# Compressed attention with sixteen seen rows, selection over a round's blocks, and a reordered front of a sparse attention kernel

## The chip, the cores and the metric

The kernel is one program on the 8 cores of one Trainium2 chip. Two cores share one of four sequences: the sparse attention of the whole sequence is done on both, and each core writes the output for its own half. The metric is the device time of the slowest core in microseconds (us).

## The reference, cut to what matters

A sequence has n = 1024 tokens of width 256; there are 8 key heads with 4 query heads each (32), and a head has 8 elements. The layer before the change's reach is a projection; behind it lie a second attention and two dense layers, which the change doesn't touch.

```python
ck = relu(kb @ k_cw1 + k_cb1) @ k_cw2 + k_cb2     # 64 blocks of 16 keys, cv alike
ck = concatenate([mem_ck, ck]); cv = concatenate([mem_cv, cv])
csim = einsum(q, ck) * SCALE                      # block j seen if 16 * (j + 1) - 1 < n
csim = where(cmask, csim, NEG)
c_out = softmax(csim) @ cv
imp = csim[..., 1:].mean(over the 4 heads of a group)
imp = softmax(concatenate([-1000, imp]))[..., 1:]
sel_vals, sel_idx = top_k(imp, 8); fine_gate_mask = sel_vals > 1e-10
f_out = attention over the 8 selected blocks and the token's own block (causal)
s_out = attention over a sliding window of 64 keys
out = gate0 * c_out + gate1 * f_out + gate2 * s_out
```

## The kernel before, in words

The program is a row of blocks with a barrier between them: project_a (0 to 74 us of the profile), attention_a (to 578 us), a dense stage, project_b, attention_b and a last dense stage.

project_a normalises the rows, projects queries and keys and splits each of their values into three bf16 parts. VectorE, ScalarE and GpSimd share this. Queries go to HBM (write_queries, L350, tensor qd, in four parts: i = 0 and 1 hold the queries of rounds 0 to 3, i = 2 and 3 those of rounds 4 to 7), so do the keys (L342, kd). The compressed keys are made last (steps cka to cklo) and loaded into the first 48 rows of Kc (L363); GpSimd loads the compressed values (L639). At the end of the block SyncE waits for these and for the writes.

attention_a does 8 rounds of 4 key heads and 256 queries: round r takes query stretch T = r // 2 and half r % 2 of the key heads (round_of). A round has 4 steps (n), one for each key head; a step has 6 + 4T score banks of 512 columns. The plan counts time in such score banks: STEP_AT is 0, 6, 12, ... and 24, 48, 88 at the starts of rounds 1, 2 and 3, and 384 in all. For each bank TensorE computes scores (scores, through the helper add, L985), ScalarE exponentiates (L1195), GpSimd clears the causal triangles (L1433), and TensorE multiplies by the values.

The maximum of each query is needed ahead of its scores, as it stands in the contraction as rows of Q (rows 112 and 113, split in two). So each round has its maxima computed ahead, through pairs of PSUM banks that VectorE reduces:

- comp (comp_max, L987, 2 groups of 32 matmuls, 64 columns each, reduced at L1263 over 1024 columns) and imp (importance, L1001, the mean over the heads by accumulation, 512 columns, then block_scores, L1287). Contraction rows 48 to 111 hold the seen mask: Kc has a unit matrix there, Qc the mask for this round's queries, 64 rows by 4096, 512 KB, loaded anew in each round (load_seen, L165, DMA line L168).
- The selection (selection, L1299), on VectorE: subtract the maximum, exponent on ScalarE (block_exp, L1197), sum (esum), threshold, 8 x top-8 over 63 columns (L1311), three small steps, 8 x match-and-replace (L1327), sel (L1333). GpSimd adds the own-block bias and writes bf16 (select, L1436, instruction L1444); TensorE turns it (turn_bias, L1057), ScalarE copies it (L1229), and SyncE loads it as 64 rows of Q, four times over (bias_rows, L894). chi and clo split the compressed maximum; it goes the same way (turn max1, comp_max_rows, L901).
- win (4 window maxima, L1269) and fine (6 items in rounds 0 and 1, 16 in rounds 2 and 3, 32 later; L1282). The fine ones need the bias rows. When all are in, split, turn max2 and max_rows (L912) load the maxima, and the round's scores can start.

What sets the order: make_plan (L715) gives every piece of work a due time in score banks, sorts by it, and all engines walk that list in order, each taking its own entries. A piece that isn't ready stops all behind it on its engine. The work ahead of round 0 has negative times and is in the order first, second; round_work (L681) lists the maxima that are interleaved with a round's scores: windows and fine items of round r + 1, compressed maxima and importance of round r + 2, spread over the round, which begins AHEAD = 9 banks early; with_selection (L695) puts selection steps between them. SyncE's DMAs are written out by hand in one order (the loop behind L930), with waits for s_pv, the count of banks used. A small side work in round 1 makes the ternary weights of a dense layer (tabs, tsum, total, tcut0, tcut1; on VectorE the tcut steps are passes over 1280 columns), and rounds 2, 4 and 7 carry parts of the dense layer.

Load order on SyncE at the front of attention_a: window keys 0, seen rows 1, compressed queries 1, bias rows 0, compressed maxima 0, window rows, queries 1 (first half), maxima 0, window keys 1, queries 1 (second half), bias rows 1, compressed maxima 1, seen rows 2, compressed queries 2, window rows 2, a wait for the query writes 2 and 3, the second half of the keys; then in round 0 window keys 2, seen rows 3, compressed queries 3, the ternary weights (1.3 MB), 13 later weights, and behind a wait for 12 used banks the queries of round 2.

## Time and profile before

| what | value |
|---|---|
| median of 3 runs | 835.33 us (835.14 to 836.38) |
| profiled execution | 834.82 us |
| its span, slowest core (3) | 833.1 us |
| spans of all cores | 824.9 to 833.1 us |
| granted clock, core 3 | 0.889 |
| TensorE busy | 637.3 us (76%) |
| VectorE busy | 477.3 us (57%) |
| ScalarE busy | 377.1 us (45%) |
| GpSimd busy | 158.5 us (19%) |
| bytes moved by DMA | 46.45 MB |

How to read it: the shares are means over stages with different limits, so they say little of any one. In rows of the timeline the first number is the start in us from the span's beginning, the second the duration of the group, xN the number of instructions merged, and the bracket the idle time of that engine before it with what ended it. PE is TensorE, PEld its weight loads, DVE VectorE, ACT ScalarE, POOL GpSimd, SP SyncE, SPq the instructions with which SyncE issues DMAs, PEq TensorE's sequencer, here at a block's barrier. The clock is the share of the full TensorE clock, 2.4 GHz, that was granted; 0.50 is 1.2 GHz.

### The profile page before, as it was taken

The page shows a single profiled execution, that of the slowest core. Times are in us where ns is not written, and L with a number is a line of the kernel's source. Part 1 is how long each engine was busy: PE and PEld are TensorE (multiplying, and loading weights), DVE is VectorE, ACT ScalarE, POOL GpSimd, SP SyncE. Part 2 cuts the span into 40 slices and gives each one's busy share as a digit, 9 for nine tenths or more (in the row PEclk, how much of TensorE's full clock was granted, in tenths as well). Part 3 has the DMA queues.
Part 4 walks back from the last instruction along what each step waited for, and adds up shares of the span by engine and source line. Part 5 has one row for each costly group of instructions (what it writes and reads, how often), then busy time and mean ns, then how long its engine had stood idle before and what let it go on. Part 6 is the DMA issues. An engine that isn't in the chain of part 4 may idle for free. (4 is left out here: it accounts for less than half of the span.)

```text
span 833.1 us, 19417 instructions; the slowest of 8 cores (824.9 to 833.1 us)
## 1 busy us (share of the span) xinstructions
PE 637.3 (76%) x6432; PEld 358.7 (43%) x6432; DVE 477.3 (57%) x933; ACT 377.1 (45%) x712; POOL 158.5 (19%) x413
## 2 busy tenths in 40 slices
PE   2962534487679989999899998895634789998767
PEld 2532423354445645556444443452522354453246
DVE  3574843577767588866988772100272877773042
ACT  1232002263365455654666677765132046666611
POOL 0053001222334322332223212323000000000000
PEclk9985556887899999999999999998777789999979
DMA  7588448415252232520220100001902201100000
GB/s 175 128 164 189 104 72 155 118 24 85 36 81 45 30 63 37 89 35 3 46 35 7 30 2 4 2 2 16 173 1 83 62 13 37 53 2 2 1 0 26
DMA packets 54258, 46.45 MB, mean 56 GB/s; under 512 B 11919, under 2 KB 49431, under 8 KB 53523
## 3 DMA queue, kind: packets, MB, share of 16 engines
q1 hardware_dynamic: 54099, 45.18, 27.5%
q8 instruction: 56, 0.92, 0.5%
q14 instruction: 39, 0.32, 0.2%
q0 software_dynamic: 64, 0.03, 0.0%
HBM read 32.86 MB, written 5.77 MB: 46 GB/s over the span
## 5 line engine op out<-in xcount | busy, mean ns | idle before, releaser
L1195 ACT ACTIVATE A_probs<-A_psum 128x512 f32<-128x512 f32 x384 | 215.0, 598 | 151.9 <-PE A_psum L985 149.4
L1282 DVE TENSOR_REDUCE A_max<-A_psum 128x1 f32<-128x768 f32 (+6 forms) x172 | 175.7, 1043 | 46.8 <-PE A_psum L985 46.3
L985 PE MATMUL A_psum<-A_Q,A_K 114*128 114x512 bf16 x288 | 100.0, 387 | 10.8 <-ACT A_probs L1195 9.4
L985 PE MATMUL A_psum<-A_K,A_Q 112*128 112x512 bf16 (+3 forms) x384 | 96.2, 343 | 14.5 <-DVE A_max L1282 11.6
L2486 DVE TENSOR_REDUCE B_max<-B_psum 128x1 f32<-128x512 f32 x128 | 81.0, 684 | 22.6 <-PE B_psum L2334 21.8
L2468 ACT ACTIVATE B_probs<-B_psum 128x512 f32<-128x512 f32 x128 | 72.0, 596 | 43.8 <-PE B_psum L2334 43.3
L985 PE MATMUL A_psum<-A_probs,Vf 128*32 128x256 f32 (+1 forms) x1280 | 79.9, 367 | 2.8 <-ACT A_probs L1195 1.2
L1433 POOL TENSOR_SCALAR_AFFINE_SELECT A_probs<-A_probs 128x256 f32<-128x256 f32 (+1 forms) x96 | 47.6, 498 | 148.3 <-ACT A_probs L1195 125.8
L1269 DVE TENSOR_REDUCE A_max<-A_psum 128x8 f32<-128x1024 f32 x32 | 38.7, 1222 | 34.6 <-PE A_psum L985 33.8
L2334 PE MATMUL B_psum<-B_Kb,B_Q 128*128 128x512 bf16 (+3 forms) x128 | 45.9, 358 | 14.3 <-PEq L1979 11.0
L985 PEld LDWEIGHTS A_psum<-A_K,A_Q 112*128 112x128 bf16 x384 | 30.5, 101 | 51.7 <-issue 40.5
L985 PEld LDWEIGHTS A_psum<-A_probs,Vf 128*32 128x32 f32 x1280 | 35.0, 110 | 38.6 <-issue 25.8
L2334 PE MATMUL B_psum<-B_Q,B_Kb 128*128 128x512 bf16 (+3 forms) x128 | 42.3, 338 | 6.1 <-ACT B_probs L2468 5.1
L985 PE MATMUL A_psum<-A_Kc,A_Qc 112*128 112x64 bf16 x512 | 23.9, 212 | 28.8 <-PEq L295 15.9
L985 PE MATMUL A_psum<-A_causal_q,A_identb 128*128 128x128 bf16 (+2 forms) x216 | 45.0, 244 | 0.0
L985 PE MATMUL A_psum<-A_KW,A_Q 112*64 112x128 bf16 x512 | 26.0, 260 | 21.7 <-DMA A_Q<-qd 12.7
L985 PEld LDWEIGHTS A_psum<-A_Q,A_K 114*128 114x128 bf16 x288 | 25.1, 98 | 38.5 <-issue 30.0
L2334 PE MATMUL B_psum<-B_corners,B_identb 128*128 128x32 bf16 x256 | 36.8, 182 | 0.0
L2391 PE MATMUL B_psum<-B_probs,B_V 128*32 128x512 f32 x256 | 34.1, 604 | 3.4 <-ACT B_probs L2468 3.4
L985 PEld LDWEIGHTS A_psum<-A_Kc,A_Qc 112*128 112x128 bf16 x512 | 22.0, 111 | 32.5 <-issue 31.6
L1362 DVE RECIPROCAL A_weights<-A_out_rows 128x24 f32<-128x24 f32 x32 | 9.4, 294 | 45.4 <-ACT A_out_rows L1214 45.4
L985 PEld LDWEIGHTS A_psum<-A_KW,A_Q 112*64 112x64 bf16 x512 | 20.8, 133 | 28.3 <-issue 28.1
(293 smaller groups left out, 1002.7 us busy)
## 6 DMA issues: line engine op xcount, KB each, us to landing
A_Qc<-in_qc_rows SPq DMA_DIRECT2D x8, 512.0 KB
A_Q<-A_biasT SPq DMA_DIRECT2D x32, 128.0 KB, 4.7
qd<-p_split SPq DMA_DIRECT2D x8, 384.0 KB, 5.6
A_Q<-qd SPq DMA_DIRECT2D x16, 192.0 KB
B_Dk<-in_b_dk SPq DMA_DIRECT2D x8, 384.0 KB
A_Q<-qd SPq DMA_DIRECT2D x16, 128.0 KB
A_Qc<-qd SPq DMA_DIRECT2D x8, 192.0 KB
A_KW<-A_K SPq DMA_DIRECT2D x12, 120.0 KB, 4.8
```

Of the source, the lines that this page charges most:

```text
L985: return nc.tensor.matmul(out, stationary, moving, start=start, stop=True, skip_group_check=True)
L1195: nc.scalar.activation(probs[:, e % NP, :], src, ACT.Exp, scale=SCALE_A).then_inc(s_ar, 1)
L1269: op = nc.vector.reduce_max(mx[:, 0, i].rearrange("p g t -> p t g"), src.rearrange("p (t g k) -> p t g k", t=2, g=GA), AX)
L1282: op = nc.vector.reduce_max(dst, src, AX)
L1362: nc.vector.reciprocal(orc[:, n % 2], och[:, n % 2, :, :, DA]).then_inc(s_rcp, 1)
L1433: nc.gpsimd.affine_select(part, part, pattern=[[0, g], [1, P]], base=0, channel_multiplier=-1, compare_op=ALU.is_ge, fill=0.0).then_inc(s_ ...
L2334: return nc.tensor.matmul(out, stationary, moving, start=start, stop=True, skip_group_check=True)
L2391: last = nc.tensor.matmul(psum[32 * g:32 * g + 32, 5 + u % 2, :], V[p][:, kt, :], probs[:, (GB * kt + g) % NP, :], start=(kt == 0), stop=True,
L2468: nc.scalar.activation(probs[:, k % NP, :], psum[:, 3 + k % 2, :], ACT.Exp, scale=SCALE_B).then_inc(s_p, 1)
L2486: nc.vector.reduce_max(mx[:, kh, g, qt:qt + 1], src, AX).then_inc(s_rf, 1)
```

## The change

1. **Seen mask.** Of the mask only sixteen rows are left (C_MAX = 64, C_ALL = 66 in place of 112 and 114): the same sixteen for each query stretch, so each of the four Qc buffers gets them once (seen_rows). Which blocks they mask now stands in Kc, which has one copy for each of the four stretches; the six loads of compressed keys write all four. The memory key moves from column 63 to column 0, and the memory value is loaded straight into Vc.
2. **Blocks of the round.** blocks_of(r) = 16 * (r // 2 + 1): importance, compressed maxima, exponent, sum, top-8 and replacement run over 16, 32, 48 or 64 columns; the bias rows are as many. Rows of Q beyond them are cleared once by GpSimd in each of the two buffers.
3. **Bias on VectorE.** The last step writes the bf16 bias itself; GpSimd's select is gone.
4. **Plan.** Importance comes ahead of the compressed maxima, these stand first in a round's list (in rounds 0 and -1: behind the windows and half of the fine items), chi and clo come behind the top-8 steps. Ahead of round 0 the second round's importance, compressed maxima and selection stand behind the first split of maxima. The first window of rounds 2 and 3 is due at the start of the round before less 2 banks, in place of 9.
5. **Loads.** Query writes 2 and 3 go behind the block boundary, behind the window rows 2; the waits at the end of project_a go, but one; TensorE waits for the compressed values and the memory values ahead of their first use. The second half of the keys is loaded in round 1, eleven of the thirteen later weights in round 3. Queries 1 are loaded ahead of the window rows.

The core of the diff:

```diff
+C_MAX, C_ALL = 64, 66
...
-        "Kc": m.sb("A_Kc", [P, UA, NBLK], BF16),
+        "Kc": m.sb("A_Kc", [P, QT // 2, UA, NBLK], BF16),
...
+def seen_rows(eng, I, Qc, sem):
+    eng.dma_start(Qc[R_BLK:C_MAX].rearrange("r u g t -> r (u g) t"), I["qc_rows"].bitcast(BF16).unsqueeze(1)
+                  .broadcast_to([C_MAX - R_BLK, SLOTS * GA, SPAN])).then_inc(sem, 16)
...
                 for row, part in enumerate(K_PARTS):
-                    sp.dma_start(A["Kc"][DA * row:DA * row + DA], cks[:, part]).then_inc(A["s_cmp"], 16)
-                write_queries(2)
-                write_queries(3)
+                    sp.dma_start(A["Kc"][DA * row:DA * row + DA].rearrange("r T u n -> r T (u n)"),
+                                 cks[:, part].rearrange("p h n -> p (h n)").unsqueeze(1)
+                                 .broadcast_to([DA, QT // 2, COLS])).then_inc(A["s_cmp"], 16)
                 sp.wait_ge(s_vs, 32)
-                sp.wait_ge(A["s_cmp"], 16 * 6)
-                sp.wait_ge(A["s_vc"], 16 * 2)
-                sp.wait_ge(A["s_qd"][1], 32)
...
+def blocks_of(r):
+    return SPAN // BLK * (r // 2 + 1)
...
     half = len(fine) // 2
+    if r <= 0:
+        return wins + fine[:half] + comps + fine[half:]
+    return comps + wins[:2] + fine[:half] + wins[2:] + fine[half:]
...
-    second = [(1.25, "comp", 1, 0), (1.25, "comp", 1, 1), (1.5, "imp", 1, 0)] + fine
-    second = with_selection(second, 1, 4)
+    second = with_selection([(1, "imp", 1, 0), (1, "comp", 1, 0), (1, "comp", 1, 1)], 1, 0)
-    for _, tag, v, i in first + second:
+    for _, tag, v, i in first + fine + second:
...
+            if (tag, i) == ("win", 0) and r in (1, 2):
+                at = max(at, start - 2)
...
-                sp.wait_ge(A["s_qd"][2], 32)
-                sp.wait_ge(A["s_qd"][3], 32)
-                load_keys(sp, S, A, 1)
+                for i in (2, 3):
+                    write_queries(sp, S, A, i)
...
                     if r == 0:
+                        sp.wait_ge(A["s_qd"][2], 32)
+                        sp.wait_ge(A["s_qd"][3], 32)
                         ternary.load(sp, I)
-                        load_weights(sp, G, I)
+                        load_weights(sp, G, I, 0)
+                    if r == 1:
+                        load_keys(sp, S, A, 1)
+                    if r == 3:
+                        load_weights(sp, G, I, 1)
...
-                                last = add(out[:, col:col + NBLK], Qc[r % NBC][0:R_MAX, u, g, P * t:P * t + P],
-                                           Kc[0:R_MAX, u0 + u, :], col % GRP == 0)
+                                last = add(out[:, col:col + nb], Qc[r % NBC][0:C_MAX, u, g, P * t:P * t + P],
+                                           Kc[0:C_MAX, T, u0 + u, 0:nb], col % GRP == 0)
...
-                        op = nc.vector.tensor_scalar(selb[:], rep[:], 0.0, -NEG, ALU.is_lt, ALU.mult)
+                        op = nc.vector.scalar_tensor_tensor(out=bias[:].rearrange("p (u t) n -> p u (t n)", u=SLOTS),
+                                                            in0=rep[:].rearrange("p (u t) n -> p u (t n)", u=SLOTS), scalar=0.0,
+                                                            in1=own, op0=ALU.is_ge, op1=ALU.mult)
```

## Rows read from the trace of the kernel before

**Rows 1.** cores view: core, span, mean granted TensorE clock

```profile
core 3: 833.1 us, clock 0.889
```

**Rows 2.** busy time by stretch: us, then PE, PEld, DVE, ACT, POOL, clock, DMA

```profile
59.00:75.00 16.00, 0.06 (x3) 0.08 (x3) 6.04 (x10) 4.09 (x6) 8.53 (x11) 0.50 0.90 192
75.00:98.30 23.30, 12.18 (x202) 11.23 (x203) 17.15 (x46) 3.08 (x4) 2.82 (x19) 0.50 0.51 107
...
123.10:167.90 44.80, 22.01 (x296) 14.29 (x295) 21.20 (x50) 10.16 (x19) 8.02 (x23) 0.69 0.68 134
167.90:217.90 50.00, 35.32 (x483) 21.37 (x485) 38.92 (x74) 20.91 (x41) 16.07 (x41) 0.84 0.36 59
217.90:240.00 22.10, 17.77 (x256) 11.13 (x256) 14.30 (x23) 10.09 (x21) 8.21 (x20) 0.80 0.05 6
240.00:405.00 165.00, 154.86 (x1924) 90.32 (x1925) 124.75 (x246) 95.48 (x185) 52.48 (x147) 0.99 0.31 50
```

**Rows 3.** TensorE's waits from 75 to 600 us: total, times, longest

```profile
PE A_psum L985 <- PEq L295: 15.9, 1, 15.9
PE A_psum L1061 <- POOL A_bias L1444: 13.2, 3, 7.0
PE A_psum L985 <- DMA A_Q<-qd: 12.7, 2, 6.6
...
PE A_psum L985 <- DMA A_Qc<-qd: 10.7, 1, 10.7
...
PE A_psum L985 <- DMA A_KW<-A_K: 6.3, 1, 6.3
PE A_psum L985 <- issue: 4.9, 1, 4.9
```

**Rows 4.** timeline, SyncE's queue and GpSimd, end of the projections

```profile
65.04 4.17 SPq L363 DMA_DIRECT2D A_Kc<-p_kres  x6
...
68.16 1.59 POOL L639 DMA_DIRECT2D A_Vc<-c_cv  x2
69.31 3.94 SPq L350 DMA_DIRECT2D qd<-p_split  x4
```

**Rows 5.** timeline, 75 to 101 us: first selection to first fine scores

```profile
74.95 1.87 PE L985 MATMUL A_psum<-A_Kc,A_Qc 112*128 112x64 bf16 x32 [15.94 <-PEq L295]
...
81.63 1.28 ACT L1200 ACT_TABLE_LOAD   x1 [14.70 <-DVE A_imp L1296]
...
89.23 1.25 POOL L1444 TENSOR_TENSOR A_bias<-A_selected,A_own_bias 128x512 bf16<-128x512 f32 x1 [12.95 <-DVE A_selected L1333]
...
92.84 2.71 SPq L898 DMA_DIRECT2D A_Q<-A_biasT  x4
...
98.27 1.04 PE L985 MATMUL A_psum<-A_K,A_Q 112*128 112x256 bf16 x4
```

**Rows 6.** groups by form: DVE's maxima and selection steps

```profile
L1282 DVE TENSOR_REDUCE A_max<-A_psum 128x2 f32<-128x768 f32 x16 | 15.1, 945 | 5.8 <-PE A_psum L985 5.6
L1327 DVE MATCH_REPLACE8 A_rep<-A_top,A_imp 128x63 f32<-128x63 f32 x64 | 12.7, 207 | 0.0
...
L1296 DVE TENSOR_TENSOR A_imp<-A_psum,A_impmax 128x512 f32<-128x512 f32 x8 | 5.5, 692 | 0.8
L1294 DVE TENSOR_REDUCE A_impmax<-A_psum 128x8 f32<-128x512 f32 x8 | 5.5, 692 | 0.8
```

**Rows 7.** timeline, 111 to 130 us: first max split to the first round

```profile
112.75 2.40 SPq L912 DMA_DIRECT2D A_Q<-A_maxT  x4
...
116.32 1.32 SPq L205 DMA_DIRECT2D A_KW<-A_K  x2
...
122.15 1.06 PE L985 MATMUL A_psum<-A_KW,A_Q 112*64 112x128 bf16 x16 [6.30 <-DMA A_KW<-A_K]
...
124.05 4.70 SPq L177 DMA_DIRECT2D A_Qc<-qd  x3
```

**Rows 8.** timeline, TensorE, a group of 32 compressed matmuls at full clock

```profile
274.89 1.10 PE L985 MATMUL A_psum<-A_Kc,A_Qc 112*128 112x64 bf16 x32
```

More of the change, by code:

```diff
@@ L784, in make_plan @@
         plan.append((t + d, tag, 0, 0))
-    return sorted(plan, key=lambda e: e[0])
+    return sorted((e for e in plan if e[1] != "select"), key=lambda e: e[0])
 A_PLAN = make_plan()
@@ L1283, in maxima @@
                     op.then_inc(s_dr, 1)
-                nb = NBLK - 1
                 def block_scores(w):
```

217 lines of the change are left out of this document (118 added, 99 removed).

## The prediction, made before the changed kernel ran

> **What bounds the kernel now.** I read the cores first: the slowest is core 3, and the profiled execution took 834.82 us around its span of 833.1, so 1.7 us lie outside; the median of the three runs, 835.33, stands 0.5 above it [rows 1]. Then the busy time by stretch. The sparse attention runs from 75 to 578 us. From 240 on TensorE is busy 154.9 of 165 us at a clock of 0.99: that part is bound by TensorE, and nothing in this change takes much work from it. Before 240 it is another kernel: no work at all from 59 to 75, 12.2 of 23.3 us from 75 to 98, 22.0 of 44.8 from 123 to 168, at clocks of 0.50 to 0.69, then 35.3 of 50 at 0.84 [rows 2]. So the question is what TensorE waits for there, and the list of its waits says it: the block boundary 15.9, the bias from GpSimd 13.2 in three waits, queries 12.7 in two, compressed queries 10.7, window keys 6.3, and one gap of 4.9 for which the trace names nothing [rows 3]. Together 63.7 us, and nearly every one is touched by the change. A wait removed is a gain only if what stood behind it is ready sooner too, so I follow the chain marker by marker.
>
> **Block boundary.** Before, SyncE issues the six compressed key loads from 65.0 to 69.2, then four query writes up to 73.25, and the block ends after that; GpSimd's last work ends at 69.75 [rows 4]. TensorE starts at 74.95 [rows 5]. The writes of parts 2 and 3 now go behind the block, and the four waits at its end but one go too. From SyncE's last issue, 73.25, to TensorE's start lay 1.7 us; the same behind 69.75 gives 71.5. TensorE itself still waits for the compressed keys, six loads that are now four times as large each (32 KB, eight rows); that landing is not in a row, and lies between the last issue, 69.2, and 74.95, when the block had waited for it. I take 72, near the front as the issue is 2.8 us back: 3.0 us earlier; bounds 1 and 3.5. The memset of 64 rows of Q on GpSimd (once in each block) lies beside work of others: GpSimd is busy 2.8 of 23.3 us there [rows 2].
>
> **First selection.** Before: matmul at 74.95, bias ready on GpSimd at 89.23 + 1.25 = 90.48, so 15.5 us [rows 5]. After, importance goes first, over 16 columns of blocks. A maximum over 512 takes 0.69 and over 768 0.95, so about 1 ns an element and 0.18 fixed [rows 6]: 128 elements 0.31, a compressed maximum of 256 elements 0.44 where it was 1.2. The chain is then: matmuls 1.9; clear, maximum and subtract with their gaps 1.0; table load 1.28 [rows 5] and exponent, 1.7, beside which the two compressed maxima run, which the matmuls feed late, so 0.7 more; sum and threshold 0.6; eight top-8 steps 0.9; the split and three small steps 1.4; eight replacements, 0.21 each for 63 elements [rows 6] and less for 15, 1.2; the last step, which now makes the bias on VectorE, at most the 0.69 of a two-source pass over 512 [rows 6]. Sum 10.1. GpSimd's 1.25 and the hand-over go with it. Gain 5.4; the unknown is the fixed cost of the short steps: bounds 3 and 7. From the bias to the first fine scores it took 7.8 us (turn, copy, four row loads from 92.84, first scores at 98.27 [rows 5]); the loads carry a quarter of the bytes, I take 0.5 off, bounds 0 and 1.5.
>
> **First fine maxima.** From 98.27 to the first row load of the maxima at 112.75 [rows 5, 7] are 14.5 us, with round 1's importance and selection between the six items. The selection now stands behind. An item is six matmuls of 256 columns; four take 1.04 [rows 5], so 1.6, times six 9.6, a last maximum 1.2, split, turn and copy 1.4: 12.2. Gain 2.3, bounds 1 and 3.5. So far 3.0 + 5.4 + 0.5 + 2.3 = 11.2.
>
> **Into round 0.** Before, the maxima loads (2.4 us), then window keys at 116.32, which TensorE waits for until 122.15 [rows 7]. The order on SyncE is kept there, so the window keys' 5.8 us stay, and the stretch moves by the same 11.2. What is new is that round 0's first three scores, the turned bias of round 1 and its selection on VectorE run beside it, instead of ahead or behind. That is the cover for the second selection; if scores ended first, it would cost its own 6 us.
>
> **Compressed queries of round 2**, the wait of 10.7. They are issued at 124.05, behind a 512 KB load of seen rows, with two more such loads and the second half of the keys after them on the same queue. The seen rows are now 128 KB and loaded once for each of the four buffers, and the compressed maxima come 6 score steps later behind the windows and half of the fine items. From the bias of round 1 SyncE has some 8 us of issues to these queries and 7 to 12 us until they are there, against about 14 us of TensorE's work. I take 3 left: gain 7.7, bounds 2 and 10.7.
>
> **The gap of 4.9** falls while the weights are loaded (DMA share 0.68 in its stretch [rows 2]). Nine of the eleven small weight loads move to round 3, but four query writes of 384 KB come in. Gain 0 to 4.9; I take half, 2.4.
>
> **Queries of rounds 2 and 3**, 6.6 and 6.1 us. The windows of these rounds are put 7 score steps later in the plan, behind importance and compressed maxima; at over 1 us a step that hides a load of 6.5 us. But SyncE reaches the first one only behind the four writes, a wait for two of them, and the ternary weights of 1.3 MB. I take 4.6 and 3.1 of the two, bounds 0 and 12.7 together.
>
> **Bias from GpSimd.** Of 13.2 us the first 7.0 is in the first selection's sum; the two others have 6.2, one of them in front of the window keys' wait. I take 2.8, bounds 0 and 4.
>
> **VectorE and TensorE work.** In the 50 us of round 1 VectorE is busy 38.9 [rows 2], so it is next to bind. A round with 32 columns loses two times 0.53 on the compressed maxima, three times 0.35 around importance and some 0.8 on the short steps, and gains 0.3 for the bias. Compressed matmuls of 64 columns follow each other in 1.87/32 = 58 ns at the low clock and 1.10/32 = 34 at the full one [rows 5, 8]. Full credit for the columns would be 64 matmuls times 34 ns times 0.75, 0.5 and 0.25, twice each: 6.5 us; no credit, 0. I take 3.0 for VectorE and TensorE together, bounds 1 and 7. The Trainium skill, TensorE: Matmul & The Clock Gate, section "Wait — 56ns, not 53.3ns?", has a rule that speaks against the column cut: a matmul never follows another in under about 25 ns, however few its columns. No row here has a narrower one to hold against it. By it the cut saves at most 9 of 34 ns, 3.5 us in place of 6.5, and this term would be 2.5, the sum 36.8.
>
> **Clock.** From 168 to 240 TensorE is busy 53.1 us at about 0.83 [rows 2], after gaps of 4 to 7 us. At 0.95 that work would take 6.7 us less. Part of it waits for others anyway: 2.5, bounds 0 and 6.7.
>
> Nothing else moves: fewer contraction rows change no column count; the gate step only moves behind the first selections; the second half of the keys and the later weights, now loaded in rounds 1 and 3, are needed a round or more behind their issue.
>
> **Sum.** 11.2 + 7.7 + 2.4 + 4.6 + 3.1 + 2.8 + 3.0 + 2.5 = 37.3, from 834.82 to 797.5, from the median of 835.33 to 798.0. All low ends give 8 off, all high ends 62, neither likely.
>
> **Rivals.** (a) *The waits come back under other names.* Removed waits turn into VectorE's: round 1's sixteen fine items at 0.95 to 1.2 us, four windows, a selection, and now both halves of the ternary cut in one stretch. The queue keeps its debt, as 1.5 MB of query writes stand in front of round 3's compressed queries. Then only the front (11.2) and half of the 26 behind it come: 24 off, 811. For it: VectorE at 38.9 of 50. Against: it idles 23.6 of 44.8 us in the stretch before [rows 2]. (b) *All of it comes.* No debt in the queue, the gap gone, and the clock up before round 1: 11.2 + 10.7 + 4.9 + 12.7 + 4 + 5 + 5 = 53 off, 782. (c) *Slower.* The clock stays at its low level, 1.2 GHz. It was at 0.50 from 59 to 98 us with TensorE at most half busy [rows 2], and the change thins its work further. Should it stay there for all the work that lay between 168 and 285 us (35.3 at 0.84, 17.8 at 0.80 and 42 at 0.99: 86 us at full clock), that stretch takes 172 us instead of 117, 55 more against the 26 gained by then: near 864. It decides from some 35 us of full-clock work done at half clock. Against it: the clock reached 0.84 with gaps of 6 us in between, and they get fewer. (d) *It does not do what it says*: every landing is simply later by what was gained, because the queue's bytes per us set the pace (192 GB/s at 59 to 75 us [rows 2]); then it stands at 835. Against: from 75 to 98 the DMA share is 0.51, and about 2 MB of bytes go.
>
> **How the numbers follow.** Forecast 0.53 (range of its own 786 to 808), (a) 0.24, (b) 0.15, (c) 0.05, (d) 0.03. The predicted time is the forecast's 798. The range 776 to 820 takes in the forecast, most of (a) and (b), and leaves out (c), (d) and their outer parts, about 0.17. A measurement of this kernel tells 0.2%, 1.7 us, from no change. Faster 0.92, the same 0.03, slower 0.05.
>
> **What would show it.** Right: the attention's first matmul near 72 us; the bias ready near 82; the first score bank near 104 and the first window of round 1 near 111; no wait of over 3 us for compressed queries; TensorE's waits for queries under 5 in sum; no wait for GpSimd's bias; TensorE above 0.9 busy from about 205 on, and its span from there to the end as before. A wrong step would show as the same waits at the same places (queue), as TensorE waiting for VectorE's maxima by over 12 us between rounds 1 and 2 (rival a), or as a clock of 0.5 beyond 150 us (rival c). Groups of 32 compressed matmuls that still take 1.10 us would show the columns bought nothing. If the first matmul is not before 74, the four copies of the keys cost what the writes gave.

## The result, and the profile after

The changed kernel takes 805.48 us, median of 4 runs (802.47 to 805.63), beside 835.86 for the kernel before on the same chip: ratio 0.9631, 95% interval 0.9601 to 0.966, about 30 us faster. The prediction said 798.0 (776 to 820). One of the four runs of the kernel before, at 851.19, was in a slower state of the chip; without it their median is the 835.33 from which the prediction counted. The profiled execution took 805.63 us around a span of 804.1. The cores view and the busy time by stretch of its slowest core, to be held against [rows 1, 2]:

```profile
core 4: 804.1 us, clock 0.887
```

```profile
59.00:75.00 16.00, 1.43 (x48) 1.36 (x48) 4.34 (x10) 3.87 (x5) 8.01 (x7) 0.50 0.63 119
75.00:98.00 23.00, 14.95 (x133) 8.26 (x133) 16.26 (x46) 2.76 (x4) 2.19 (x21) 0.57 0.60 108
...
145.00:190.00 45.00, 35.06 (x449) 19.55 (x441) 35.79 (x69) 19.01 (x37) 14.71 (x40) 0.80 0.31 54
190.00:215.00 25.00, 22.59 (x305) 12.20 (x304) 18.84 (x47) 15.19 (x32) 11.85 (x30) 0.87 0.30 53
215.00:375.00 160.00, 149.45 (x1867) 87.32 (x1868) 119.18 (x232) 90.30 (x175) 46.05 (x134) 0.99 0.23 40
```

The full stretch starts at 215 where it started at 240, and is as full as before (149.5 of 160). The clock in front of it is no higher: 0.80 and 0.87. TensorE's waits from 75 to 600 us, beside [rows 3]:

```profile
PE A_psum L1009 <- DVE A_max L1313: 14.0, 21, 4.2
...
PE A_psum L1009 <- DMA A_KW<-A_K: 5.1, 2, 4.0
...
PE A_psum L1087 <- DVE A_bias L1367: 3.3, 2, 2.1
PE A_psum L1009 <- DMA A_Q<-A_maxT: 3.0, 2, 2.6
```

The query waits (12.7 us), GpSimd's bias (13.2) and the nameless gap (4.9) are gone; in place of GpSimd's bias TensorE waits 3.3 us in two waits for the bias on VectorE. The gap was on some cores only: five of the eight had it (4.9, 2.8, 2.2, 1.3 and 1.0 us), three did not, and on the slowest it ended at 150.3 us, ahead of score step 9. Compressed queries are waited for on five of the eight cores, 1.4 to 4.4 us, where it was 8.6 to 12.2 on all. From the timeline of the front, beside [rows 4, 5, 7]:

```profile
62.96 6.31 SPq L371 DMA_DIRECT2D A_Kc<-p_kres  x6
66.09 1.98 POOL L644 DMA_DIRECT2D A_Vc<-c_cv  x2
73.11 1.80 POOL L1444 MEMSET A_Q<- 64x2048 f32 x1 [5.04 <-POOLq L306]
...
73.51 1.43 PE L1009 MATMUL A_psum<-A_Kc,A_Qc 64*128 64x16 bf16 x48 [17.91 <-PEq L306]
...
80.18 1.92 PE L1009 MATMUL A_psum<-A_KW,A_Q 112*64 112x128 bf16 x32 [3.95 <-DMA A_KW<-A_K]
...
81.40 0.69 DVE L1367 SCALAR_TENSOR_TENSOR A_bias<-A_rep,A_own_bias 128x512 bf16<-128x512 f32 x1
...
84.45 2.58 SPq L913 DMA_DIRECT2D A_Q<-A_biasT  x4
...
87.43 1.01 PE L1009 MATMUL A_psum<-A_K,A_Q 64*128 64x256 bf16 x4 [2.29 <-DMA A_Q<-A_biasT]
...
100.20 3.38 SPq L927 DMA_DIRECT2D A_Q<-A_maxT  x4
...
105.11 1.44 PE L1009 MATMUL A_psum<-A_Q,A_K 114*128 114x512 bf16 x3 [2.55 <-DMA A_Q<-A_maxT]
...
109.94 1.06 PE L1009 MATMUL A_psum<-A_KW,A_Q 112*64 112x128 bf16 x16 [1.10 <-DMA A_KW<-A_K]
```

The bias is ready at 82.09, the first fine scores start at 87.43, the first score bank at 105.11. But the key loads are issued over 6.3 us where it was 4.2, and the attention block begins at 73.11, 5.0 us behind the end of GpSimd's last issue. The view of this load's line tells when its data landed (start of the issues, then the time to the landing):

```profile
L644 POOL DMA_DIRECT2D A_Vc<-c_cv x2: 867/987/1107, 66.1 to 67.2; - x2
DMA to landing us min/median/max: 3.6/4.6/5.5
```

The second of the two loads was issued from 67.2 and landed 5.5 us later, at 72.7; the block began 0.4 us behind that. This 0.4 us is the same on each of the eight cores.

One core's times wander by up to 3 us between executions, so from here on I compare **marks**: the moment at which a given instruction starts, as the median over the eight cores. A score step is one score bank (a round has 24, 40, 56 or 72), and a mark is the compressed score nearest to it.

```
mark (us)                       before   after   lead   lead predicted
first key load issued             65.1    63.7    1.4
first attention matmul            75.0    73.6    1.4      3.0
first bias row load               92.9    84.7    8.2      8.4
first fine scores                 98.1    87.7   10.4      8.9
first maxima row load            112.6   100.3   12.3     11.2
first score bank                 122.3   105.2   17.1     11.2
score step 9                     147.7   123.7   24.0     18.9
score step 51                    235.2   200.5   34.7     37.3
score step 111                                   35.9     37.3
score step 187                                   32.5     37.3
end of the attention             575.1   544.2   30.9     37.3
```

The 11.2 at the first score bank is that of the sum; the prediction's list of signs had this bank near 104, which is a lead of 18. So the lead grows faster in front than the sum had it, grows less from step 9 to 51 (10.7 us against 18.4), and 5 us of it are given back behind step 111, where the prediction had nothing.

### The profile page after: what moved, and what is told of

It reads as the page before. It is cut to its first block and busy times, and to the rows that moved or that the text cites. A ratio compares the mean times of both kernels' runs of the same rounds, so it can differ in the third digit from the quotient of the medians.

```text
span 804.1 us, 19379 instructions; the slowest of 8 cores (795.6 to 804.1 us)
## 1 busy us (share of the span) xinstructions
PE 642.0 (80%) x6414; PEld 353.1 (44%) x6432; DVE 466.1 (58%) x933; ACT 376.9 (47%) x712; POOL 153.8 (19%) x407
## 5 line engine op out<-in xcount | busy, mean ns | idle before, releaser
L1009 PE MATMUL A_psum<-A_Q,A_K 114*128 114x512 bf16 x288 | 101.7, 395 | 10.2 <-ACT A_probs L1225 5.8
L1009 PE MATMUL A_psum<-A_K,A_Q 112*128 112x512 bf16 (+8 forms) x384 | 97.1, 348 | 11.7 <-DVE A_max L1313 8.8
L1009 PE MATMUL A_psum<-A_probs,Vf 128*32 128x256 f32 (+1 forms) x1280 | 82.3, 376 | 3.4 <-ACT A_probs L1225 1.4
L1009 PEld LDWEIGHTS A_psum<-A_K,A_Q 96*128 96x128 bf16 (+3 forms) x384 | 31.3, 103 | 49.8 <-issue 38.6
L2360 PE MATMUL B_psum<-B_Kb,B_Q 128*128 128x512 bf16 (+3 forms) x118 | 42.2, 357 | 13.4 <-PEq L2005 10.0
L2360 PE MATMUL B_psum<-B_Q,B_Kb 128*128 128x512 bf16 (+3 forms) x120 | 40.0, 338 | 6.6 <-ACT B_probs L2494 4.6
L1009 PEld LDWEIGHTS A_psum<-A_Q,A_K 114*128 114x128 bf16 x288 | 25.2, 99 | 39.2 <-issue 29.9
L1009 PE MATMUL A_psum<-A_Kc,A_Qc 64*128 64x16 bf16 (+3 forms) x512 | 17.9, 183 | 24.5 <-PEq L306 17.9
L1485 POOL TENSOR_TENSOR A_weights<-A_weights,GT 128x24 f32<-128x24 f32 x32 | 8.2, 256 | 137.3 <-DVE A_weights L1398 137.3
L1009 PEld LDWEIGHTS A_psum<-A_causal_q,A_identb 128*128 128x128 bf16 x216 | 20.4, 100 | 26.0 <-issue 5.3
L2360 PEld LDWEIGHTS B_psum<-B_Kb,B_Q 128*128 128x128 bf16 x128 | 12.8, 100 | 37.7 <-issue 35.1
```

Of the source, the lines that this page charges most:

```text
L1009: return nc.tensor.matmul(out, stationary, moving, start=start, stop=True, skip_group_check=True)
L1485: nc.gpsimd.tensor_tensor(orc[:, z], orc[:, z], gate, ALU.mult).then_inc(outs.sem, 1)
L2360: return nc.tensor.matmul(out, stationary, moving, start=start, stop=True, skip_group_check=True)
```

## The experiments

Twelve kernels, each an edit of the changed kernel unless said otherwise. Their ratios to the kernel before have intervals of about 0.4% to either side, 3 us, so between experiments the marks decide. Of the edits only the core lines are shown.

**The changed kernel again.** No edit.

> The changed kernel once more, on the chip of the next three, as their measure. Every theory: 803 to 807 us, about 30 under the kernel before; attention's first matmul at 73 to 74 us, attention's end near 544, so some 31 us ahead of the kernel before. If it lands outside 800 to 810, differences of under 1% between experiments can't be read from times and I go by markers inside the span.

Ratio 0.9634 (0.9596 to 0.9673); the first matmul at 73.4, the end of the attention 0.5 us earlier than in the first profile. Marks up to the first fine scores repeat within 0.3 us, later ones within 0.6; this is the measure for the rest. Between kernels that do not differ ahead of the first matmul it is wider: their first matmul lies between 72.5 and 73.6, so a difference of 1 us in front tells little.

**All 64 blocks again.**

```diff
+def cols_of(r):
+    return NBLK
...
-                    (T, u0), nb = round_of(r), blocks_of(r)
+                    (T, u0), nb = round_of(r), cols_of(r)
...
-                    nb = blocks_of(w)
+                    nb = cols_of(w)
```

> All 64 blocks again in the compressed maxima, importance and selection of every round; all else as changed, the plan too. Mine (columns are worth what the rows of after show: 29.8 ns a matmul in place of 58, 0.3 to 0.4 us a maximum in place of 1.2): the first bias is ready 3.5 to 5 us later (near 86 in place of 82), the first fine scores by the same; then some more per round on VectorE where it is the last wait; 6 to 9 us slower than the changed kernel, near 813. Rival (only the first selection stands on the path, the rest is hidden): 3.5 to 5 us, near 810. Rival by the term of the prediction (3.0 for all later columns together with 3 of the first): near 811. If it is under 2 us, the first selection's gain came from the order of its steps and not from the columns.

Ratio 0.977 (0.974 to 0.9801): clearly slower than the changed kernel, by some 11 us; the end of the attention is 11.9 us later, more than any theory said. Timeline, core 4:

```profile
74.86 2.71 PE L1014 MATMUL A_psum<-A_Kc,A_Qc 64*128 64x64 bf16 x48 [16.66 <-DMA A_Kc<-p_kres]
77.04 0.69 DVE L1329 TENSOR_REDUCE A_impmax<-A_psum 128x8 f32<-128x512 f32 x1
...
78.44 2.57 DVE L1299 TENSOR_REDUCE A_max_comp<-A_psum 128x16 f32<-128x1024 f32 x2
...
78.67 1.01 PE L1014 MATMUL A_psum<-A_Kc,A_Qc 64*128 64x64 bf16 x16 [1.10 <-DVE A_imp L1331]
...
116.72 1.03 PE L1092 MATMUL A_psum<-A_identb,A_bias 128*64 128x128 bf16 x8 [5.34 <-DVE A_bias L1372]
```

The time of a group includes the run of its last matmul to the end, so the distance between two matmuls is the difference of two groups, divided by the difference of their counts: (2.71 - 1.01)/32 = 53 ns for 64 columns. For 16 it is (1.43 - 0.57)/32 = 27 ns, from rows shown at the rule on narrow matmuls below. From the first matmul to the bias row load it is 14.2 us in place of 11.1: 3.1 from the columns. Only 0.9 of it are the matmuls ahead of the first maximum (2.2 us against 1.3); the rest is VectorE's steps. Then the lag behind the changed kernel grows from 2.4 us at the first score bank to 6.0 at step 3, 7.7 at step 9, 9.5 at step 33, 10.7 at step 51 and 11.9 at the end; the last 2 us of this arise behind step 187, where the clock fell on seven of the eight cores (see the gate step below). As its first matmul came 1.1 us earlier than in the changed kernel, the lag counted from there is 13.0. The largest single wait is the 5.34 us for the bias of round 1 in the last row, where the changed kernel had 1.14. The selection of a round is one dependent chain, bias, turn, load, fine scores, and in the first two rounds it stands on the path; the prediction had priced later columns as VectorE's and TensorE's busy time alone.

**Second selection ahead again.**

```diff
-    second = with_selection([(1, "imp", 1, 0), (1, "comp", 1, 0), (1, "comp", 1, 1)], 1, 0)
+    second = with_selection([(1, "imp", 1, 0), (1, "comp", 1, 0), (1, "comp", 1, 1)] + fine, 1, 4)
...
-    for _, tag, v, i in first + fine + second:
+    for _, tag, v, i in first + second:
...
-            late = at + 2.5 if v == 0 else 2.5
+            late = at + (2.5 if v == 0 else 0.5)
```

> Importance, compressed maxima and selection of round 1 ahead of and between round 0's fine items again, as before, with the new columns. Mine: the first maxima rows are asked for 2 to 3.5 us later (near 103 in place of 100), as round 1's 32-column selection no longer runs under the first scores, and the end moves by the same: 2 to 3.5 us slower, near 808. Rival (the fine items wait for their bias rows anyway, so the second selection fits into the 6 us in which TensorE turns, copies and loads the bias): no later than now, 805 or a little faster. Rival 2 (VectorE in round 0 is relieved, and the compressed queries of round 2 wait less): 1 to 2 us faster.

Ratio 0.9708 (0.9675 to 0.9741). The first maxima row load is asked for 6.3 us later, the end of the attention comes 4.2 later. I had said 2 to 3.5 for both. Of the 6.3, 1.2 stand ahead of the fine scores, and most of the rest is in this line (core 4):

```profile
97.26 1.03 PE L1087 MATMUL A_psum<-A_identb,A_bias 128*64 128x128 bf16 x8 [3.71 <-DVE A_bias L1367]
```

The turn of round 1's bias stands between two fine items, and TensorE stops until VectorE has made that bias. So the turn must not be in the middle, more than the selection's VectorE time; that is read from this wait, and no run moved the turn alone.

**Values loaded by SyncE.**

```diff
+                sp.wait_ge(dve.sem, dve.at(0, "cva"))
+                for hp in range(2):
+                    sp.dma_start(A["Vc"][NBLK * hp + 1:NBLK * hp + NBLK, hp, :, 0:DA], cv[:]).then_inc(A["s_vc"], 16)
...
-                    nc.gpsimd.dma_start(A["Vc"][NBLK * hp + 1:NBLK * hp + NBLK, hp, :, 0:DA], cv[:]).then_inc(A["s_vc"], 16)
```

> The compressed values are loaded by SyncE behind the compressed keys instead of by GpSimd. The boundary gained nothing though four writes left it. Mine: the first block ends only when GpSimd's own DMA has landed, 4.1 to 4.6 us after its issue; without it the block ends with SyncE's last issue near 70.5, the first matmul comes at 71.5 to 72.5 in place of 73.5 to 74, 1 to 2 us earlier on the cores that waited for the barrier, and nothing on those that wait for the keys; in time 0 to 1.5 us faster. Rival (the barrier follows SyncE's last issue, which comes 1.4 us later here): 1 to 1.5 us slower. Rival (the landing of the four key copies sets it on all cores): no change within 0.5 us.

Ratio 0.9628 (0.9593 to 0.9662), no change in time; from the first key issue to the first matmul 8.9 us instead of 10.3, but the key issue came 0.8 us later, so that the mark of the first matmul is the same. Timeline, core 3:

```profile
62.24 7.97 SPq L371 DMA_DIRECT2D A_Kc<-p_kres  x6
...
70.31 1.67 SPq L376 DMA_DIRECT2D A_Vc<-c_cv  x2
72.59 1.80 POOL L1444 MEMSET A_Q<- 64x2048 f32 x1 [7.16 <-POOLq L306]
...
73.02 1.43 PE L1009 MATMUL A_psum<-A_Kc,A_Qc 64*128 64x16 bf16 x48 [18.14 <-DMA A_Kc<-p_kres]
```

The block now begins 0.6 us behind SyncE's last issue (71.98), where it began 5.0 behind GpSimd's; on the eight cores it is 0.6 to 0.7. So the changed kernel's boundary hung on GpSimd's own load. But the next thing is 0.4 us behind it: TensorE waits for the keys themselves.

**A short exit.** The keys are loaded once in the projection; one load in the attention block makes the other three copies, and the values are loaded there by SyncE too.

```diff
-                    sp.dma_start(A["Kc"][DA * row:DA * row + DA].rearrange("r T u n -> r T (u n)"),
-                                 cks[:, part].rearrange("p h n -> p (h n)").unsqueeze(1)
-                                 .broadcast_to([DA, QT // 2, COLS])).then_inc(A["s_cmp"], 16)
+                    sp.dma_start(A["Kc"][DA * row:DA * row + DA, 0], cks[:, part]).then_inc(A["s_cmp"], 16)
...
+                sp.dma_start(Kc[0:R_BLK, 1:].rearrange("r T u n -> r T (u n)"),
+                             Kc[0:R_BLK, 0].rearrange("r u n -> r (u n)").unsqueeze(1)
+                             .broadcast_to([R_BLK, QT // 2 - 1, UA * NBLK])).then_inc(A["s_cm3"], 16)
```

> The compressed keys are loaded once in the projection (six loads of the size of before), their three other copies by one load in the attention block; the compressed values are loaded there too, by SyncE; GpSimd issues no load in the projection. With GpSimd's load moved to SyncE the block ended 0.6 us behind SyncE's last issue (it had been 4.5 to 5.4 us behind GpSimd's), and the first matmul then came 2.8 us behind the last key issue, waiting for the keys. Mine: key issues take 4.2 to 5 us again, the exit is at 69 to 70, the first matmul 7 to 7.5 us behind the first key issue where it is 9.9 now: 2.5 us earlier, and 1.5 to 2.5 us in the time, near 802. Rival (the landing, not the exit, sets the first matmul, and it takes the same from the first issue): first matmul within 0.5 us of now. Rival (what is gained in front is lost at the compressed queries, since a load of 1.2 MB more stands ahead of those of round 1 and 2): first matmul earlier, the end not.

Ratio 0.9633 (0.9595 to 0.9671). Timeline, core 2:

```profile
63.08 4.10 SPq L371 DMA_DIRECT2D A_Kc<-p_kres  x6
67.97 1.80 POOL L1451 MEMSET A_Q<- 64x2048 f32 x1 [1.71 <-POOLq L306]
...
71.76 1.43 PE L1012 MATMUL A_psum<-A_Kc,A_Qc 64*128 64x16 bf16 x48 [16.04 <-DMA A_Kc<-p_kres]
```

The key issues take 4.1 us again and the block begins at 68; TensorE stands ready and waits 4.6 us behind the last issue until the keys are there. First issue to first matmul: 8.7 us, so 1.6 won, not 2.5 to 3. It scatters: two later kernels with the same exit took 8.1 and 9.3, and kernels with the changed kernel's exit 9.4 to 10.3. The lead of 1.3 holds until step 187 and is gone by step 215 (0.4 behind); there the clock was lower, as told below at the gate step. Both theories had a part: the exit was worth something, the landing takes most of what is left.

**Writes 2 and 3 in the projection again.**

```diff
+                for i in (2, 3):
+                    sp.wait_ge(pool.sem, pool.at(0, f"rl{i}"))
+                    write_queries(sp, S, A, i)
                 sp.wait_ge(s_vs, 32)
...
-                for i in (2, 3):
-                    write_queries(sp, S, A, i)
```

> The query writes 2 and 3 are issued in the projection again, behind the compressed keys; the waits at the end of the block stay away. Mine (the block's end hung on GpSimd's own load and on the key loads, not on the writes): SyncE's last issue moves from 70 to 73 or 74, the first matmul comes 0 to 1.5 us later; the compressed queries of round 2 and the queries behind them are no later, as the writes are out of their way; in time within 1 us of the changed kernel. Rival (the prediction's step: moving the writes gives 3.0 us): the first matmul 3 us later, near 808. Rival 2 (the writes behind the block delay rounds 2 and 3): 1 to 2 us faster.

Ratio 0.969 (0.9647 to 0.9734); the first matmul 2.3 us later, the first bias row load 5.2 later, the end 4.5 later. Here I had predicted least and missed. Core 2, waits from 75 to 545 us:

```profile
PE A_psum L1010 <- DMA A_KW<-A_K: 6.2, 1, 6.2
```

The writes move SyncE's last issue to 76.7 on that core, and behind the block the first window keys wait in the queues behind 1.5 MB of writes. TensorE's program has the first windows ahead of the turn of the first bias, so the bias, made in time at 86.08 there, is turned 2 us late. Without the writes the same wait is 3.3 to 4.8 us and ends before the bias is ready. On the eight cores the wait is 6.2 to 8.0 here and the turn comes 2.0 to 3.8 us behind the bias, where it was at most 0.6. That the 1.5 MB hold the keys up in the queues is argued from their order. The writes' move is worth 4.5 us, half at the boundary and half at a load that I had taken for untouched.

**Old order in round 0.**

```diff
-        return wins + fine[:half] + comps + fine[half:]
+        return wins[:2] + comps + wins[2:] + fine
```

> In round 0 the compressed maxima and importance of round 2 stand ahead of the last two windows and all fine items again, as before. Mine (the place behind the windows and half the fine items hides the compressed queries of round 2): TensorE waits 4 to 8 us for compressed queries where it waits 0 to 4 now, score steps 3 to 15 come 3 to 6 us later, near 808. Rival (the seen rows loaded once are what made the queries early; the place is worth nothing): the wait stays under 3, within 1 us of the changed kernel. Rival 2 (VectorE's ring is what binds round 0): no change either, and the waits are for maxima at any order.

Ratio 0.9675 (0.9629 to 0.9721); score step 9 comes 5.6 us later, the end 3.9. Timeline, core 4:

```profile
120.66 1.44 PE L1009 MATMUL A_psum<-A_Kc,A_Qc 64*128 64x32 bf16 x48 [9.45 <-DMA A_Qc<-qd]
```

The wait is back at 8.8 to 9.7 us on all cores, nearly its old 10.7, although the seen rows are a quarter of their bytes. The place in the plan hid most of the load; in the mean over the cores the wait is 9.2 us, against 10.9 in the kernel before, so the smaller load alone hid 1.7.

**No hold of the windows.**

```diff
-            if (tag, i) == ("win", 0) and r in (1, 2):
-                at = max(at, start - 2)
```

> The windows of rounds 2 and 3 are no longer held until two score steps before the round. Mine (the hold is what hides the queries' loads): the waits for queries come back, 2 to 6 us each, together 3 to 7, and TensorE's span from slot 15 on is later by as much: 808 to 811. Rival (the loads are sooner anyway, since writes and weights left the queue ahead of them): no wait over 1 us, within 1 us of the changed kernel. Rival 2 (the hold makes VectorE's work bunch, and the waits of round 3 on the compressed maxima come from it): 1 to 2 us faster.

Ratio 0.9596 (0.9556 to 0.9637), the end of the attention 1.4 us earlier by the marks. My theory fails in size: queries are waited for on six cores, once, for 1.0 to 3.5 us. Against this the stretch up to step 39 is won back with more: TensorE's longest wait for fine maxima there is 2.3 to 2.8 us in place of up to 4.2, since VectorE's items lie less close (rival 2).

**Old order from round 3 on.**

```diff
+    if r >= 3:
+        return wins[:2] + comps + fine[:half] + wins[2:] + fine[half:]
     if r <= 0:
```

> From round 3 on two windows stand ahead of the compressed maxima of the round after next again, as before; rounds 0 to 2 as changed. The changed kernel is 35.9 us ahead of the one before at the start of round 4's middle and 30.6 behind round 5: some 4 to 5 us are given back. Mine (the new order puts three compressed items with little for TensorE in a row, and TensorE waits for VectorE's maxima behind them): the lead stays at 34 to 36 us to the end, 2 to 4 us faster, near 801. Rival (it is given back because TensorE's clock and the pairs' stage had slack before, whatever the order): within 1 us. Rival 2 (the compressed queries' load is later than the old place): slower by 1 to 3.

Ratio 0.9597 (0.9558 to 0.9635). It is 1.2 us ahead of the changed kernel at step 111, 3.1 at step 187 and 3.0 at the end: some 2 of the 5 us come back, between these steps.

**The last gate step later.**

```diff
-    plan += [(STEP_AT[SLOTS * (2 * T - 1)] + 12, "gate", T, 0) for T in range(1, QT // 2)]
+    plan += [(STEP_AT[SLOTS * (2 * T - 1)] + (20 if T == 3 else 12), "gate", T, 0) for T in range(1, QT // 2)]
```

> The changed kernel with one step moved: VectorE's gate step of the last pair of tiles (two instructions, 0.25 and 1.35 us) stands 8 score steps later. In the changed kernel it falls beside the last replacement and the bias step of 0.85 us that was GpSimd's before, and TensorE then waits 3.0 us for fine maxima near 378 us, on every core looked at; in some executions its granted clock falls behind that wait (0.90 to 0.95 from 370 to 405 us where the kernel before had 1.00 on all cores). Mine: the wait goes to under 1 us and the clock stays at 1.00 there, so the end is 2 to 4 us earlier, near 801.5, as for the late order of rounds 3 on. Rival (VectorE is behind by its sum of work, not by this step): the wait moves to a later fine item, within 1 us of the changed kernel. Rival 2 (the order of the three compressed items is what costs): within 1 us as well, and the lead at score step 111 to 187 is unchanged in both.

Ratio 0.9597 (0.9556 to 0.9638), the end 2.3 us earlier by the marks (1.2 ahead at step 187, so 1.1 from this place; nothing ahead of it was edited, so the other 1.2 is scatter). VectorE and TensorE on core 4, first the changed kernel:

```profile
378.38 0.25 DVE L1403 TENSOR_SCALAR GT<-GT 128x192 f32<-128x192 f32 x1
...
378.73 1.35 DVE L1405 RECIPROCAL GT<-GT 128x192 f32<-128x192 f32 x1
...
380.40 0.85 DVE L1367 SCALAR_TENSOR_TENSOR A_bias<-A_rep,A_own_bias 128x512 bf16<-128x512 f32 x1 [0.17 <-DVE A_rep L1358]
381.18 3.07 DVE L1313 TENSOR_REDUCE A_max<-A_psum 128x1 f32<-128x896 f32 x3
...
382.40 0.54 PE L1009 MATMUL A_psum<-A_K,A_Q 112*128 112x512 bf16 x2 [2.98 <-DVE A_max L1313]
```

and the one with the gate step moved:

```profile
375.80 0.69 DVE L1367 SCALAR_TENSOR_TENSOR A_bias<-A_rep,A_own_bias 128x512 bf16<-128x512 f32 x1 [0.17 <-DVE A_rep L1358]
...
377.64 0.54 PE L1009 MATMUL A_psum<-A_K,A_Q 112*128 112x512 bf16 x2 [1.24 <-DVE A_max L1313]
```

Gate step and bias step in a row kept the fine maxima waiting 3.0 us, and TensorE with them; apart, 1.2. Busy time from 370 to 405 us on core 0, changed kernel and then this one:

```profile
370.00:405.00 35.00, 30.64 (x318) 14.25 (x316) 27.43 (x31) 19.04 (x36) 6.55 (x20) 0.90 0.11 21
```

```profile
370.00:405.00 35.00, 31.46 (x346) 14.85 (x344) 30.47 (x41) 21.42 (x40) 8.39 (x27) 1.00 0.14 23
```

The clock in that stretch is 1.00 on all eight cores here and in the kernel before. In the changed kernel it is below on two (0.90 on core 0, 0.95 on core 1). The mean hides a short, deep fall: on core 0 of the changed kernel TensorE waits from 371.4 to 374.3, and from 374 to 380 the clock is at its lower level of 1.2 GHz, with TensorE nearly full:

```profile
374.00:380.00 6.00, 5.67 (x35) 2.40 (x36) 2.27 (x3) 2.14 (x5) 0.63 (x1) 0.50 0.01 3
```

Over all kernels, each in its one profile: with the 3.0 us wait (nine kernels) the clock of this stretch is below 1.00 on 46 of 72 cores, from one core in the changed kernel's second run to all eight with the short exit, the values on SyncE or no hold; with the late order, whose wait is 1.9, on six of eight; in the three with a wait of at most 1.2 (this one and the two below) on one of 24. What it costs is in the time from step 187 to 215. In the changed kernel the six cores at the full clock take 31.1 us for it and the other two 33.4 and 32.1; with the short exit, below the full clock on all eight, it is 32.2 to 33.4; with the gate step moved 29.9 on all. So the lower clock costs 1.0 to 2.3 us on a core. In this stretch the leads of the short exit and of the values on SyncE were lost, and some 2 us of no hold's 3.6. That the clock fell because of the wait is argued: where there was a wait of 1.9 or 3.0 us the fall began behind it, and without such a wait it came on one core only. That core had waits of at most 0.5 us, so the wait is not the only way to it, and with the wait 26 of 72 cores kept the full clock.

**Together.** No hold, old order from round 3 on, short exit, gate step later, and the ternary cut's second half moved from 20 to 32 score steps behind its start.

> All that helped in one kernel: no hold of the windows of rounds 2 and 3 (3 us faster alone), the old order from round 3 on (3 us), keys copied in the attention block and values loaded there by SyncE (0.7 us in the first matmul, lost again later), the last gate step 8 score steps later, and the second half of the ternary cut 12 score steps later, behind the wait of 3.0 to 4.2 us for a maximum that follows it near 184 us. Mine: the parts that stand at different places add up, 3 + 2 + 1 + 2 to 3: 795 to 798. Rival (they all give back the same slack of VectorE): 800 to 802, no better than one of them.

797.84 us, ratio 0.9556 (0.9516 to 0.9597), the end of the attention 7.6 us earlier than in the changed kernel. Its leads over that kernel are 2.0 at the first matmul, 1.0 at step 9, 4.0 at step 111, 5.9 at step 187, 7.6 from step 215 on. The parts add up roughly: alone they were 1.4 (no hold), 3.0 (late order), 2.3 (gate step) and -0.4 (short exit) at the end, 6.3 in all. The move of the ternary cut has no run of its own. Its interval lies below that of the changed kernel's first measurement and just touches that of the second. No kernel here has a lower ratio.

**Half a hold.** As together, but round 2's first window held until four score steps before round 1.

```diff
+            if (tag, i) == ("win", 0) and r == 1:
+                at = max(at, start - 4)
```

> The kernel of the joined changes, with the first window of round 2 held until four score steps before round 1 (it stood two before in the changed kernel, and not held in the joined one, where TensorE waited 2.1 us for queries there and was 2.4 us behind at score step 21, though 3.8 us were won by step 39); round 3's windows stay free. Mine (the query wait at 140 us goes, and VectorE's bunching before step 39 stays away, since the ternary cut's second half has left it): 1 to 2 us faster than the joined kernel, near 796. Rival (what is won at step 21 is lost by step 39, as VectorE has the same items in a shorter stretch): the same within 1 us.

Ratio 0.956 (0.9518 to 0.9602): no difference in time. By the marks of its one profile it is slower than the joined kernel, though: first matmul 2.0 us later with the same front, end of the attention 5.5 later; the time from the one to the other is 468.5 us against 465.9. (That execution took 802.91 us, more than four of its five other runs, 797.92 to 801.4.) No core waits for the queries of rounds 2 and 3 any more, and the wait of 4.2 us for fine maxima between 150 and 195 us is back on all eight, where the joined kernel had at most 3.0 on seven of them. So the rival's mechanism is seen, the same VectorE items in a shorter stretch: from step 9 to 21 it is 2.3 us faster than joined, from 21 to 39 it is 5.1 slower, more than the rival's 1. Whether the time differs stays open.

## Why the prediction was right, and where its steps were not

**Sign and size** were right: 30 us of 37.3 (29.9 from 835.33 to 805.48), inside the range and inside the forecast's own 786 to 808. But 805.5 is nearer to rival (a)'s 811 than to 798, and that it came so near is partly luck: at the first score bank the lead was 5.9 us more than the sum, and later steps were short by 12.3 (0.8 up to step 9, 7.7 up to step 51, 3.8 behind it).

**Block boundary, 3.0: wrong.** From the first key issue to the first matmul nothing was won; the 1.4 us of the mark are there at the key issue already. What stood behind the removed writes is GpSimd's load of the values: on all eight cores the block began 0.4 us behind its landing, while SyncE's last issue had ended 0.4 to 4.5 us before that. It stood there already in the kernel before: on core 3 the load, issued at 69.1, landed at 74.0, 0.7 us behind the last write's issue. The key loads, four times as large, took 6.3 us to issue where it was 4.2, but they did not hold the block; TensorE waited for the keys themselves on three cores, 0.2 us longer at most. I had put GpSimd's end at 69.75, the end of its issue [rows 4], and counted 1.7 us from there. The row shows an issue, and the block began 5 us behind it. The Trainium skill, Perfetto Trace Analysis, section "DMA Instruction — SWDGE (GPSIMD)", says that the end shown for such a load is that of its descriptors, not of its data; the traces of this case agree (5.0 us with the load on GpSimd, 0.6 without). The sign that I had written down, a first matmul not before 74, was missed by 0.4 us. Its reading, that the copies cost what the writes gave, is not shown: with the values on SyncE a run without the large copies (the short exit, 8.7 us from key issue to first matmul) is no faster than the one with them (8.9). With the writes put back the first matmul is 2.3 us later; there the key issues are long and the writes come behind them.

**First selection 5.4 and row loads 0.5:** measured 6.8 to the row load and 2.2 from there to the fine scores. From the first matmul to the bias it is 8.6 us (73.51 to 82.09) where I had worked out 10.1; the row loads, a quarter of the bytes, gave four times my figure.

**First fine maxima 2.3:** measured 1.9. Right by luck: the old order costs 6.3 with the new columns, as the turn in the middle stops TensorE. Why it cost less in the kernel before, with a longer chain around it, no run shows.

**Window keys, 0:** wrong. I had said that their 5.8 us stay. The first scores follow the maxima load by 4.9 us instead of 9.7: the windows of round 1 start three score steps later in the new plan, so that their keys load under the first scores, and the first of these windows waits 1.1 us at 109.94 [rows 7]. I had named these scores as cover for the selection and not put into the sum that they cover this load as well, although my list of signs had the first score bank near 104 and the first window near 111 (109.9 on core 4). It is 4.8 us of lead that the sum did not have.

**Compressed queries 7.7:** measured 6.9 from the first score bank to step 9. Right in size, mostly for the reason given second: the place does it, and the smaller seen rows do 1.7 (8.8 to 9.7 us of wait return with the old order). The 6.9 also hold what the nameless gap gave, about 1 us on the median core; on the slowest its whole 4.9 lies here and not behind step 9, where the sum had its 2.4.

**Step 9 to 51, 18.4 in six terms:** measured 10.7. The waits removed there are real: 12.7 for queries, of which I had counted 7.7, 3.8 for GpSimd's bias and, on core 3, 4.2 for ScalarE. (The gap of 4.9 lay ahead of it.) Against them, from 123 to 190 us TensorE now waits 6.5 us for fine maxima and 2.1 for the bias on VectorE. That would be rival (a)'s mechanism, at about half its price and under its mark of 12 us; VectorE is busy 35.8 of 45 us there. The clock term, 2.5, gave nothing: the 57.6 us of TensorE's work from 145 to 215 had 0.83, as before. The column term, 3.0 with bounds 1 to 7, was mis-sized most: columns are worth 11.9 in all, 3.1 of them in the first selection and about 9 later, of which 2 lie at the fall of the clock behind step 187. That is at or above its upper bound, since a chain that stands on the path was priced as busy time.

**"Its span from there to the end as before": wrong by 5 us.** I costed the bias's move to VectorE at 0.3 a round, hidden. In round 5, where the last selection (round 7's) is made, it lands beside the gate step, and the order of round 3 on costs another 2. Of the 3.4 us lost between steps 111 and 187 the late order recovers 1.9; 1.5 stay open. Of the 1.6 behind step 187 moving the gate step recovers 1.1.

**The rule on narrow matmuls.** The prediction took 58 and 34 ns from a group's time divided by its count, and its last matmul's run to the end is in that. By differences its own rows give (1.10 - 0.63)/16 = 29 ns for 64 columns at the full clock [rows 8]. The changed kernel's, core 4, first at 1.2 GHz and then at the full clock:

```profile
75.66 0.57 PE L1009 MATMUL A_psum<-A_Kc,A_Qc 64*128 64x16 bf16 x16 [0.72 <-DVE A_imp L1326]
...
234.13 0.97 PE L1009 MATMUL A_psum<-A_Kc,A_Qc 64*128 64x48 bf16 x32
...
235.36 0.57 PE L1009 MATMUL A_psum<-A_Kc,A_Qc 64*128 64x48 bf16 x16
...
289.11 1.09 PE L1009 MATMUL A_psum<-A_Kc,A_Qc 64*128 64x64 bf16 x32 [0.32 <-DVE A_max L1313]
...
291.84 0.64 PE L1009 MATMUL A_psum<-A_Kc,A_Qc 64*128 64x64 bf16 x16
```

At the full clock 48 columns follow each other in (0.97 - 0.57)/16 = 25 ns and 64 in 28 (29 above); 32 columns are no faster, 26 ((0.96 - 0.55)/16, from 138.46 and 140.01). The floor of about 25 ns of the Trainium skill, TensorE: Matmul & The Clock Gate, section "Wait — 56ns, not 53.3ns?", holds here: the lowest that this case shows is 25. At 1.2 GHz 64 columns take 53 ns, 48 take 40, and 32 and 16 both 27. So narrower matmuls pay at the low clock down to 32 columns, and hardly at the full one, where the prediction's full credit of 6.5 us should have been 5.6, or about 1.5 down to the lowest seen. The columns' worth lay in VectorE's steps and in the chain.

**The other rivals.** (b), all of it, failed by the VectorE waits and the clock. (c), the clock stays low, did not come: 0.99 from 215 on. (d), the queue sets the pace, has no support in time, but the writes' half at the window keys would be its mechanism on a small scale; that is argued.

## What to carry to other kernels

Ask of each removed wait what is second there, and look at the issue rows of software-driven loads as starts, not ends: the block's end here came 0.4 us behind their landing. A chain that ends in a load is on the path with all its steps, so price its steps, not its engine's share. When a step moves to another engine, look up what else stands beside it in the later rounds, too: 0.85 us beside a gate step of 1.6 made a wait of 3 us. Look at a gap on all cores before pricing it from the slowest, and take the distance of two matmuls from the difference of two groups.

## What was not expected of the hardware

A block without a load on GpSimd was left 0.6 to 0.8 us behind SyncE's last issue. One with it was left 3.5 to 5.3 us behind the end of GpSimd's last issue, always 0.4 behind the landing. Six loads of 32 KB with a repeated source took 4.5 to 8.5 us to issue there, differently from core to core, where six of 8 KB took 4.1 to 5.2. Matmuls of 16 and of 32 columns followed each other in the same 27 ns at 1.2 GHz. And a wait of 3.0 us in an otherwise full stretch went with a fall of the clock to 0.50 for some us behind it on 46 of 72 cores; with a wait of 1.9 it was six of eight, with at most 1.2 one of 24. Where it came it cost 1.0 to 2.3 us.
